# State loop of a two-layer kernel: eight term buffers, B made first, the FFN's rounding at the softplus, scalings and C copies spread over the states

## The chip, the cores and the metric

One Trainium2 chip, all 8 cores. Each core runs the same program on its own data: a core pair shares one of four sequences of 1024 tokens, and each core of the pair owns 512 of them. The cores exchange nothing. The metric is the device time in microseconds (us) of the slowest core; less is better.

## The reference

Two layers on x of shape 4 x 1024 x 128. Layer 0 is banded attention plus a top-2-of-8 mixture of experts. Layer 1, where the change lies, is a state-space branch plus a feed-forward (FFN) branch whose operands are rounded to FP4 by blocks of 16:

```python
xn = layernorm(x)
# state-space branch: 256 channels, 16 states
xs, res = split(xn @ W_in, 2)
u = silu(conv(xs) + conv_b)                   # 4 taps
dt_raw, Bm, Cm = split(u @ W_x)               # 64, 16, 16
delta = clip(softplus(dt_raw @ W_dt + b_dt), 0.001, 0.1)
dA  = exp(delta[..., None] * A)               # A = -exp(A_log)
dBu = delta[..., None] * u[..., None] * Bm[:, :, None, :]
h_t = dA_t * h_{t-1} + dBu_t ;  y_t = sum_n h_t[:, n] * C_t[n]
branch1 = (y + u * D) * silu(res) @ W_out
# FFN branch
h = silu(q(xn) @ q(w_gate).T) * (q(xn) @ q(w_up).T)
branch2 = q(h) @ q(w_down).T                  # q: scale by block maximum, round to the FP4 grid, scale back
out = x + branch1 + branch2
```

## The kernel before

All is one hand-ordered program: every engine has its own list of instructions, and semaphores tie the lists together (`wait_ge` before an instruction, `then_inc` after one). An engine never overtakes its own list.

Channels lie on the partitions, as two groups g of 128, and time on the free axis, as two halves h of 512. The other core's half of the sequence (h = 0, the prefix) is needed only for the state that it leaves behind; the own half (h = 1) is needed in full. So the state loop has `STEPS` = 32 steps k, two for each of the 16 states n.

* Steps 0 to 15 (the prefix). For each g, VectorE's `carry` (L1394 to L1399) multiplies a 128x512 decay with a 128x512 input term and sums it into one column of `carried`. The decay is the exponential of a sum of step sizes (`suffix`, made by VectorE's scan at L1372), taken by ScalarE in `decay` (L685 to L694) into PSUM bank g; there is one bank per group, so ScalarE may write the next decay only after VectorE has used the last (`h_s`).
* Steps 16 to 31 (the own half). VectorE's `scan` (L1401 to L1406) runs the recurrence, `times_c` (L1408 to L1412) multiplies by C, and TensorE adds the products up in PSUM (`add`, L1059 to L1062).

The input term dBu (L533) is GpSimd's (POOL's): `du` times the row of B for this state, both in SBUF. B is computed by TensorE (`states_in_out`, L989 to L994), copied out of PSUM by VectorE (L1387), written to DRAM by SyncE (L428) and read back broadcast to 128 partitions, one DMA per step (L434) into eight buffers `bs`. The terms have four buffers per group (`RING` = 4): POOL may write the term of step k only when `carry` k - 4 is done.

Before the loop, TensorE makes the raw step sizes (`step`, L982 to L987), then transposes the quantised own tokens (L1021), then B. VectorE adds the bias (`step_raw`, L1353), ScalarE takes exp and ln (`softplus`, L652 to L660), and VectorE's `prefix_sizes` (L1366 to L1373) does for each g: clip (L1358), suffix scan (L1372), `du` = delta * u (L1363).

Other work is hung into the loop at fixed steps by constants at L1477 to L1480. On VectorE: the FFN's gating and block scales after step 2, `step_raw(1)` after 3, `own_sizes` (two clips L1358, two `du` L1363) after 6 (`SIZE_AT`), and `hidden_rounded` (four instructions: L298, L299, L300, L1430, each on a 128x704 tile in SBUF) after 5 and 6 (`ROUND_AT`). On POOL: the scaling before rounding after steps 4 and 5 (`SCALED_AT`, L540) and the one after rounding after steps 8 and 9 (`UNSCALED_AT`, L540), which waits for the rounding (`grid_r`). On ScalarE: `softplus(1)` after the decays of step 4 (`SOFTPLUS_AT`), the four copies of `c_parts` (L696 to L705, the own half's B and C and their bfloat16 parts) after those of step 8 (`C_AT`), and `hq_turned` (L707 to L711), the copies of the turned FFN rows, after those of steps 11 to 14 (`DOWN_AT`). TensorE's list behind the copies is: two matmuls that subtract the bfloat16 parts (L1052), then after the last copy (`bc_r` 3) u * D into PSUM (L1085, four passes), two spreads of C (L1057), and only then the transposes (L1070) for which `hq_turned(0)` waits.

Of the kernel before, what the change touches and what calls it, by code (L numbers as in the profile page):

```python
# [7 lines left out]
F32 = mybir.dt.float32  # L8
# [13 lines left out]
N = 1024  # L22
TILES = N // P
HALF = N // 2
# [11 lines left out]
DI, NST, DTR, TAPS = 256, 16, 64, 4  # L36
# [6 lines left out]
R_MAX = R_VALID + 1  # L43
K_QK = R_MAX
K_ALL = R_MAX + 3
RING = 4
B_RING = 8
STEPS = 2 * NST

# [1 line left out]
def program(nc, x, key_edges, prefix_on, Wqkv, bqkv, Wout, bout, wrT_d, w1T_d, w2T_d, W_in, W_inT, conv_k, conv_b, W_x, W_xT,  # L51
# [8 lines left out]
    with ExitStack() as ctx:  # L60
# [49 lines left out]
        ks = [sb(f"ks{s}", [P, HPS, NPAD], BF16) for s in range(2)]  # L110
# [6 lines left out]
        bcp = sb("bcp", [96, HALF], BF16)  # L117
        x_in = sb("x_in", [P, TILES, P])
        xn0 = sb("xn0", [P, TILES, P])
# [20 lines left out]
        with ExitStack() as sec:  # L140
            bc = sb("bc", [96, N], F32, sec)
# [86 lines left out]
        def piece(flat, k):  # L228
            return flat[:, k * HALF:(k + 1) * HALF]
# [1 line left out]
        suffix = [piece(w1flat, g) for g in range(2)]  # L231
        second = w1flat[:, 2 * HALF:]
        hs = [[piece(second, 2 * g + j) for j in range(2)] for g in range(2)]
        hc = [[piece(second, 4 + 2 * g + j) for j in range(2)] + [piece(w2flat, RING + g)] for g in range(2)]
        bs = [piece(q[:, :, :].rearrange("p h n -> p (h n)").bitcast(F32), k) for q in qs for k in range(B_RING // 2)]
        dBu = [[piece(t[:, :, :].rearrange("p i d -> p (i d)"), j) for t in (x_in, xn0) for j in range(RING // 2)],
               [piece(w2flat, j) for j in range(RING)]]

        ps = ctx.enter_context(nc.psum_tensor("ps", [P, 8, 512], F32))

        def bank(i, n=1):
            return ps[:, i:i + n, :].rearrange("p a b -> p (a b)")
# [300 lines left out]
        def _(act):  # L543
# [149 lines left out]
                after(act, "h_s", 2 * (k - 1) + g + 1)  # L693
                act.activation(decays(g), delta[:, g, HALF:N] if h else suffix[g], ACT.Exp, scale=A_s[:, g, n:n + 1]).then_inc(S["dA_r"], 1)  # L694

            def c_parts():  # L696

                act.wait_ge(S["bc_p"], 2)
                act.copy(bc[:, HALF:N], bank(4)[0:96, :]).then_inc(S["bc_r"], 1)
                act.wait_ge(S["bc_r"], 2)  # L700
                act.copy(bch[0][:, :], bc[:, HALF:N]).then_inc(S["bh_r"], 1)
                act.wait_ge(S["bc_p"], 3)
                act.copy(bch[1][:, :], bank(4)[0:96, :]).then_inc(S["bh_r"], 1)
                act.wait_ge(S["bc_p"], 4)
                act.copy(bcp[:, :], bank(4)[0:96, :]).then_inc(S["bc_r"], 1)  # L705

            def hq_turned(i):  # L707
                act.wait_ge(S["hqT_p"], i + 1)
# [8 lines left out]
            for k in range(STEPS):  # L717
                for g in range(2):
                    decay(k, g)
                if k == SILU_AT:  # L720
                    for i in range(2):
                        hidden_gate(i)
                    for g in range(2):
                        conv_out(g, 1)
                    for i in range(2, OWN):
                        hidden_gate(i)
                if k == SOFTPLUS_AT:
                    softplus(1)
                if k == C_AT:
                    c_parts()  # L730
                if k in DOWN_AT:
                    hq_turned(DOWN_AT.index(k))
            for g in range(2):
# [4 lines left out]
        def _(pe):  # L738
# [243 lines left out]
            def step(h):  # L982
                pe.wait_ge(S["u_r"], 2 * h + 2)
                for g in range(2):
                    for i in range(2):
                        t = pe.matmul(bank(4 - 2 * h + g), wdx_s[:, i, g * P:(g + 1) * P], u[:, i, h * HALF:(h + 1) * HALF], start=(i == 0), stop=(i == 1))
                    t.then_inc(S["dt_p"], 1)  # L987

            def states_in_out(h):  # L989

                rows = (NST, 96)[h]
                for g in range(2):
                    t = pe.matmul(bank(4 * h)[0:rows, :], wbc_in[:, g, :, :].rearrange("p r c -> p (r c)")[:, 0:rows], u[:, g, h * HALF:(h + 1) * HALF],
                                  start=(g == 0), stop=(g == 1))  # L994
                t.then_inc(S["bc_p"], 1)
# [10 lines left out]
                conv(g, 0)  # L1006
            turn(1, 1)
            pe.wait_ge(S["o_c"], 2 * SETS)
            step(0)

            def ffn_gate(i):
# [8 lines left out]
            for i in range(OWN):  # L1020
                t = pe.transpose(bank(6)[:, i * P:(i + 1) * P], xq[:, i, :], ident[:, :])  # L1021
            t.then_inc(S["xqT_p"], 1)
            pe.wait_ge(S["xn1_r"], 1)
            states_in_out(0)
            pe.wait_ge(S["xqT_r"], 1)
            for i in range(2):
                ffn_gate(i)
# [81 lines left out]
        def _(dve):  # L1109
# [239 lines left out]
            def step_raw(h):  # L1349
                for g in range(2):  # L1350
                    dve.wait_ge(S["dt_p"], 2 * h + g + 1)

                    dve.tensor_scalar(delta[:, g, h * HALF:(h + 1) * HALF], bank(4 - 2 * h + g), bdt_s[:, g:g + 1], 20.0, ALU.add, ALU.min).then_inc(S["z_r"], 1)  # L1353
# [6 lines left out]
            def times_u(h, g):  # L1360
                half = slice(h * HALF, (h + 1) * HALF)
                dve.wait_ge(S["dl_r"], 2 * h + g + 1)
                dve.scalar_tensor_tensor(out=du[:, g, half], in0=delta[:, g, half], scalar=on_s[:, 0:1] if h == 0 else 1.0, in1=u[:, g, half],  # L1363
                                         op0=ALU.mult, op1=ALU.mult).then_inc(S["du_r"], 1)

            def prefix_sizes():  # L1366

                for g in range(2):
                    clipped(0, g)
                    dve.wait_ge(S["dl_r"], g + 1)  # L1370
                    later = delta[:, g, HALF - 1:0:-1]
                    dve.tensor_tensor_scan(suffix[g][:, HALF - 2::-1], later, later, 0.0, ALU.add, ALU.max).then_inc(S["sfx_r"], 1)  # L1372
                    times_u(0, g)  # L1373

            def own_sizes():
                for g in range(2):
# [3 lines left out]

            quantise(link1, own, xq_flat, tqx[:, :], amx[:, :], rix[:, :], OWN * P // BLK, 1e-12)
            dve.sem_inc(S["xq_r"], 1)
            step_raw(0)
            dve.wait_ge(S["xqT_p"], 1)
            dve.tensor_copy(xqT[:, :], bank(6)).then_inc(S["xqT_r"], 1)
            dve.wait_ge(S["bc_p"], 1)
            dve.tensor_copy(bc[0:NST, 0:HALF], bank(0)[0:NST, :]).then_inc(S["bc_r"], 1)  # L1387
            prefix_sizes()

            def terms_ready(k, g):  # L1390
# [35 lines left out]
            def hidden_rounded(k):  # L1426
                v = quarter(k)
                dve.wait_ge(S["scaled_r"], k + 1)
                rounding(link_q, v, tq[:, :])
                dve.tensor_tensor(v, v, tq[:, :], ALU.subtract).then_inc(S["grid_r"], 1)  # L1430

            for k in range(NST):
                for g in range(2):
                    carry(k, g)
                if k == RAW_AT:
                    step_raw(1)
                if k == SIZE_AT:
                    own_sizes()
                if k == SILU_AT:
                    for q in range(2):  # L1440
                        gated(2 * q)
                        gated(2 * q + 1)
                        hidden_scales(q)
                if k in ROUND_AT:
                    hidden_rounded(ROUND_AT.index(k))
            for n in range(NST):
                for g in range(2):
                    scan(n, g)
# [22 lines left out]
TURN_AT = (2, 3, 4, 5, 6, 7)  # L1471

SCATTER_FIRST, SCATTER_EVERY = 4, (3, 2)
SILU_AT, RAW_AT, C_AT, SOFTPLUS_AT, SIZE_AT = 2, 3, 8, 4, 6
SCALED_AT, ROUND_AT, UNSCALED_AT = (4, 5), (5, 6), (8, 9)
DOWN_AT = (11, 12, 13, 14)


# [54 lines left out]
```

## Time and profile before

| | |
|---|---|
| time, median of 3 runs | 359.12 us (356.68 to 359.44) |
| profiled execution: its own time | 356.87 us |
| span of its slowest core (core 5) | 355.1 us |
| spans of the eight cores | 341.1 to 355.1 us |
| busy in the span | PE 73%, DVE (VectorE) 65%, ACT (ScalarE) 45%, POOL (GpSimd) 35% |

The profile is one execution, all rows are of core 5, and times in them count from the start of its span. The profiled execution's own time has 1.8 us outside the span. PE is TensorE's matmul, PEld its weight load, SPq SyncE's DMA queue. "L1398" is line 1398 of the kernel. Brackets behind a row say how long the engine was idle before it, and what released it. "issue" is time in which the engine waited for nothing that the profile shows.

### The profile page before, as it was taken

The page shows a single profiled execution, that of the slowest core. Times are in us where ns is not written, and L with a number is a line of the kernel's source. Part 1 is how long each engine was busy: PE and PEld are TensorE (multiplying, and loading weights), DVE is VectorE, ACT ScalarE, POOL GpSimd, SP SyncE. Part 2 cuts the span into 40 slices and gives each one's busy share as a digit, 9 for nine tenths or more (in the row PEclk, how much of TensorE's full clock was granted, in tenths as well). Part 3 has the DMA queues.
Part 4 walks back from the last instruction along what each step waited for, and adds up shares of the span by engine and source line. Part 5 has one row for each costly group of instructions (what it writes and reads, how often), then busy time and mean ns, then how long its engine had stood idle before and what let it go on. Part 6 is the DMA issues. An engine that isn't in the chain of part 4 may idle for free.

```text
span 355.1 us, 5662 instructions; the slowest of 8 cores (341.1 to 355.1 us)
## 1 busy us (share of the span) xinstructions
PE 258.5 (73%) x2005; PEld 164.4 (46%) x2005; DVE 229.3 (65%) x471; ACT 160.2 (45%) x242; POOL 125.0 (35%) x140
## 2 busy tenths in 40 slices
PE   0791466996989999998998998966500738756565
PEld 0460244674757777776676884423100324222222
DVE  2468477992255333357815577557678479999994
ACT  2260066466254444410366544648652784343450
POOL 7300554100000000024433000069955999976500
PEclk9996555699699999999999999996855596999999
DMA  6876731978325111021100000098300455400001
GB/s 167 222 221 108 187 113 54 322 178 233 78 44 100 31 30 31 30 61 39 34 20 24 10 2 0 4 182 180 79 32 3 132 115 107 122 1 1 0 0 30
DMA packets 25267, 29.53 MB, mean 83 GB/s; under 512 B 4640, under 2 KB 18400, under 8 KB 24408
## 3 DMA queue, kind: packets, MB, share of 16 engines
q1 hardware_dynamic: 23800, 26.88, 30.9%
q0 software_dynamic: 1024, 2.10, 1.9%
q8 instruction: 16, 0.26, 0.3%
q10 hardware_dynamic: 416, 0.20, 0.3%
q14 instruction: 11, 0.09, 0.1%
HBM read 23.01 MB, written 6.06 MB: 82 GB/s over the span
## 4 chain that ended last, share of the span: by engine, by line
PE 46%; DVE 17%; DMA 10%; issue 10%; SPq 7%; ACT 7%; POOL 1%; DVEq 0%; ACTq 0%; POOLq 0%
PE ps L946 8%; DVE w1T L1406 5%; PE ps L960 4%; SPq L389 4%; PE ps L867 3%; PE ps L830 3%; PE ps L851 3%; DMA sres<-sorted_x_d 3%; DMA qs<-q_parts_d 3%; PE ps L835 3%; PE ps L853 3%; DVE negmax L1253 2%; PE ps L953 2%; PE ps L1062 2%; PE ps L979 2%
## 5 line engine op out<-in xcount | busy, mean ns | idle before, releaser
L607 ACT ACTIVATE pt<-ps 128x1024 f32<-128x1024 f32 x32 | 32.3, 1023 | 31.4 <-PE ps L853 31.4
L522 POOL DMA_INDIRECT x_in<-sorted_y_d,slot x8 | 7.7, 961 | 104.4 <-DMA sorted_y_d<-sres 93.4
L533 POOL TENSOR_TENSOR w2T<-du,qs 128x512 f32<-128x512 f32 x32 | 40.9, 1278 | 0.0
L1253 DVE TENSOR_REDUCE negmax<-ps 128x4 f32<-128x768 f32 x32 | 29.8, 954 | 13.7 <-issue 4.8
L694 ACT ACTIVATE ps<-delta,A_s 128x512 f32<-128x512 f32 x32 | 22.1, 691 | 31.9 <-DVE w1T L1406 31.6
L1062 PE MATMUL ps<-w1T,ident 128*128 128x512 f32 x44 | 23.5, 660 | 16.6 <-DVE w1T L1412 16.6
L533 POOL TENSOR_TENSOR x_in<-du,qs 128x512 f32<-128x512 f32 x16 | 20.5, 1282 | 42.3 <-DMA qs<-b_d 39.3
L851 PE MATMUL ps<-mask_k,identb 128*128 128x256 bf16 x128 | 33.0, 290 | 3.2 <-DVE negmax L1253 3.2
L853 PE MATMUL ps<-qs,ks 76*128 76x128 bf16 x256 | 32.8, 228 | 0.0
L694 ACT ACTIVATE ps<-w1T,A_s 128x512 f32<-128x512 f32 x32 | 21.1, 686 | 19.0 <-DVE carried L1398 18.6
L830 PE MATMUL ps<-ks,qs 73*64 73x192 bf16 x256 | 21.3, 309 | 10.5 <-DMA qs<-q_parts_d 5.2
L508 POOL DMA_INDIRECT sorted_x_d<-xn,slot x16 | 15.7, 980 | 35.7 <-DVE slot L1218 25.3
L853 PEld LDWEIGHTS ps<-qs,ks 76*128 76x128 bf16 x256 | 26.5, 103 | 2.4
L1321 DVE TENSOR_TENSOR by_turns<-by_turns,ps 128x352 f32<-128x352 f32 x23 | 12.0, 522 | 19.9 <-PE ps L946 19.8
L867 PE MATMUL ps<-pt,vaug 128*32 128x128 f32 x512 | 22.1, 292 | 2.0 <-ACT pt L607 2.0
L946 PE MATMUL ps<-w1T,delta 128*128 x64 | 21.7, 464 | 1.3 <-ACT att L611 1.1
L1062 PEld LDWEIGHTS ps<-w1T,ident 128*128 128x128 f32 x44 | 8.0, 200 | 29.7 <-DVE w1T L1412 26.5
L533 POOL TENSOR_TENSOR xn<-du,qs 128x512 f32<-128x512 f32 x16 | 20.3, 1268 | 3.9 <-DVE w1T L1406 3.9
L830 PEld LDWEIGHTS ps<-ks,qs 73*64 73x64 bf16 x256 | 13.1, 134 | 17.8 <-issue 10.1
L1406 DVE TENSOR_TENSOR_SCAN w1T<-ps,carried,w2T 128x512 f32<-128x512 f32 x16 | 20.3, 1267 | 0.0
L960 PE MATMUL ps<-w2T,by_turns 128*128 x138 | 19.2, 275 | 0.0
L641 ACT ACTIVATE by_turns<-ps 128x352 f32<-128x352 f32 x23 | 10.7, 464 | 18.3 <-PE ps L946 18.3
(265 smaller groups left out, 553.6 us busy)
## 6 DMA issues: line engine op xcount, KB each, us to landing
qs<-b_d SPq DMA_DIRECT2D x32, 256.0 KB, 4.6
w1T<-in_w1T SPq DMA_DIRECT2D x2, 1408.0 KB, 11.8
ks<-k_parts_d SPq DMA_DIRECT2D x36, 72.0 KB
qs<-q_parts_d SPq DMA_DIRECT2D x12, 192.0 KB
sorted_x_d<-zeros SPq DMA_DIRECT2D x1, 1472.0 KB, 8.6
w2T<-in_w2T SPq DMA_DIRECT2D x2, 512.0 KB, 15.0
sorted_y_d<-u SPq DMA_DIRECT2D x4, 256.0 KB, 2.3
k_parts_d<-w1T SPq DMA_DIRECT2D x3, 288.0 KB, 3.0
```

The lines of the kernel that those rows point to most:

```text
L533: pool.tensor_tensor(dBu[g][k % RING], du[:, g, h * HALF:(h + 1) * HALF], bs[k % B_RING], ALU.mult).then_inc(S[("dBu0_r", "dBu1_r")[g]], 1)
L607: act.activation(pt[i % 2][:, :, :, :], bank(2 * (i % 2), 2), ACT.Exp, scale=float(DH) ** -0.5).then_inc(S["p_r"], 1)
L694: act.activation(decays(g), delta[:, g, HALF:N] if h else suffix[g], ACT.Exp, scale=A_s[:, g, n:n + 1]).then_inc(S["dA_r"], 1)
L830: t = pe.matmul(o[r:r + BAND, :], qs[s % 2][0:K_QK, h, i * P + r:i * P + r + BAND], ks[s % 2][0:K_QK, h, i * P + r:i * P + r + 3 * BAND], ...
L851: pe.matmul(o, identb[:, :], mask_k[:, :], start=True, stop=False)
L853: t = pe.matmul(o[:, j * P:(j + 1) * P], ks[s % 2][0:K_ALL, h, (i + j) * P:(i + j + 1) * P], q, start=False, stop=(j == 1))
L867: t = pe.matmul(o[32 * h:32 * h + 32, (i % 4) * P:(i % 4 + 1) * P], head_block(i + j, s * HPS + h), pt[i % 2][:, h, j, :], start=False, st ...
L946: pe.matmul(bank(2 + 2 * k + t % 2)[:, 0:F], xsT(t), w1T[:, bass.ds(expert[t], 1), k, :].rearrange("p o f -> p (o f)"), start=True, stop=T ...
L960: ins = pe.matmul(bank(7 * (t % 2))[:, 0:P], hT[t % 2][0:m, c * P:(c + 1) * P], w2T[0:m, bass.ds(expert[t], 1), c, :].rearrange("p o h -> ...
L1062: pe.matmul(bank(2 + g), ident[:, :], hc[g][n % 3], start=False, stop=(n == NST - 1)).then_inc(S["y_r"], 1)
L1253: dve.tensor_reduce(negmax[:, i, :].rearrange("p (b h) -> p b h", b=2), score_rows(s, i), AX.X, ALU.max, negate=True).then_inc(S["max_r"], 1)
L1406: dve.tensor_tensor_scan(hs[g][n % 2], decays(g), dBu[g][k % RING], carried[:, g, n:n + 1], ALU.mult, ALU.add).then_inc(S["h_s"], 1)
```

## The change

The input terms get eight buffers per group: the new ones lie in `ks`, idle by then. TensorE makes the prefix's B ahead of the raw step sizes, and VectorE copies it ahead of `step_raw(0)`; the transposes' copy stays behind `step_raw(0)`. In `prefix_sizes` the order for each g becomes clip, `du`, suffix scan. The rounding of both FFN quarters moves behind step 4, where ScalarE does the softplus. `own_sizes` moves from step 6 to 8. The four C copies go one each to steps 7, 8, 9 and 10 instead of all after 8. POOL's second pair of scalings moves from steps 8 and 9 to 9 and 11. The FFN transposes stay at 11 to 14.

```diff
-RING = 4
+RING = 8
...
+        more = [[piece(t[:, :, :].rearrange("p h n -> p (h n)").bitcast(F32), j) for j in range(4)] for t in ks]
+        dBu = [[piece(t[:, :, :].rearrange("p i d -> p (i d)"), j) for t in (x_in, xn0) for j in range(2)] + more[0],
+               [piece(w2flat, j) for j in range(4)] + more[1]]
...
-            def c_parts():
...
+            def c_part(j):
+
+                act.wait_ge(S["bc_p"], max(j + 1, 2))
+                if j == 0:
+                    act.copy(bc[:, HALF:N], bank(4)[0:96, :]).then_inc(S["bc_r"], 1)
+                elif j == 1:
+                    act.wait_ge(S["bc_r"], 2)
+                    act.copy(bch[0][:, :], bc[:, HALF:N]).then_inc(S["bh_r"], 1)
+                elif j == 2:
+                    act.copy(bch[1][:, :], bank(4)[0:96, :]).then_inc(S["bh_r"], 1)
+                else:
+                    act.copy(bcp[:, :], bank(4)[0:96, :]).then_inc(S["bc_r"], 1)
...
-                if k == C_AT:
-                    c_parts()
+                if k in C_AT:
+                    c_part(C_AT.index(k))
...
             def states_in_out(h):
 
+                pe.wait_ge(S["u_r"], 2 * h + 2)
...
             pe.wait_ge(S["o_c"], 2 * SETS)
+            states_in_out(0)
             step(0)
...
-            pe.wait_ge(S["xn1_r"], 1)
-            states_in_out(0)
             pe.wait_ge(S["xqT_r"], 1)
...
                 for g in range(2):
                     clipped(0, g)
-                    dve.wait_ge(S["dl_r"], g + 1)
+                    times_u(0, g)
                     later = delta[:, g, HALF - 1:0:-1]
                     dve.tensor_tensor_scan(suffix[g][:, HALF - 2::-1], later, later, 0.0, ALU.add, ALU.max).then_inc(S["sfx_r"], 1)
-                    times_u(0, g)
...
+            dve.wait_ge(S["bc_p"], 1)
+            dve.tensor_copy(bc[0:NST, 0:HALF], bank(0)[0:NST, :]).then_inc(S["bc_r"], 1)
             step_raw(0)
             dve.wait_ge(S["xqT_p"], 1)
             dve.tensor_copy(xqT[:, :], bank(6)).then_inc(S["xqT_r"], 1)
-            dve.wait_ge(S["bc_p"], 1)
-            dve.tensor_copy(bc[0:NST, 0:HALF], bank(0)[0:NST, :]).then_inc(S["bc_r"], 1)
...
-                if k in ROUND_AT:
-                    hidden_rounded(ROUND_AT.index(k))
+                if k == SOFTPLUS_AT:
+                    hidden_rounded(0)
+                    dve.wait_ge(S["grid_r"], 1)
+                    hidden_rounded(1)
...
-SILU_AT, RAW_AT, C_AT, SOFTPLUS_AT, SIZE_AT = 2, 3, 8, 4, 6
-SCALED_AT, ROUND_AT, UNSCALED_AT = (4, 5), (5, 6), (8, 9)
+SILU_AT, RAW_AT, C_AT, SOFTPLUS_AT, SIZE_AT = 2, 3, (7, 8, 9, 10), 4, 8
+SCALED_AT, UNSCALED_AT = (4, 5), (9, 11)
 DOWN_AT = (11, 12, 13, 14)
```

## Rows read from the trace of the kernel before

**Rows 1.** Page, part 1: busy time of each engine
```profile
PE 258.5 (73%) x2005; PEld 164.4 (46%) x2005; DVE 229.3 (65%) x471; ACT 160.2 (45%) x242; POOL 125.0 (35%) x140
```
**Rows 2.** Windows: stretch, length, busy PE, PEld, DVE, ACT, POOL, clock, DMA
```profile
291.43:347.66 56.23, 37.22 (x84) 14.36 (x84) 56.23 (x64) 23.74 (x34) 36.02 (x30) 0.94 0.16 40
```
**Rows 3.** Chain that ended last, 221 to 235 us: start, length, engine, tile, line
```profile
221.52 3.67 PE ps L986 x8
...
225.63 1.83 PE ps L993 x4
...
227.49 0.69 DVE bc L1387
...
228.24 1.60 DMA b_d<-bc
...
229.86 4.36 DMA qs<-b_d
...
234.36 1.27 POOL x_in L533
```
**Rows 4.** Timeline of DVE, 228 to 242 us: start, length, line, operation
```profile
228.71 0.43 DVE L1358 TENSOR_SCALAR delta<-delta 128x512 f32<-128x512 f32 x1 [0.55 <-ACT delta L660]
229.17 1.22 DVE L1372 TENSOR_TENSOR_SCAN w1T<-delta 128x511 f32<-128x511 f32 x1
230.31 0.73 DVE L1363 SCALAR_TENSOR_TENSOR du<-delta,on_s,u 128x512 f32<-128x512 f32 x1
...
241.79 0.69 DVE L1398 CUSTOM_DVE_ANT_0 w2T<-ps,w2T 128x512 f32<-128x512 f32 x1 [0.52 <-POOL w2T L533]
```
**Rows 5.** Timeline of DVE, 254 to 264 us
```profile
254.36 0.69 DVE L1398 CUSTOM_DVE_ANT_0 w2T<-ps,w2T 128x512 f32<-128x512 f32 x1
...
259.30 0.69 DVE L1398 CUSTOM_DVE_ANT_0 x_in<-ps,x_in 128x512 f32<-128x512 f32 x1 [4.24 <-ACT ps L694]
...
260.52 0.52 DVE L298 TENSOR_SCALAR tq<-hb 128x704 int32<-128x704 int32 x1
...
262.57 0.89 DVE L1430 TENSOR_TENSOR hb<-hb,tq 128x704 f32<-128x704 f32 x1
```
**Rows 6.** Timeline of POOL, 254 to 268 us
```profile
254.88 1.27 POOL L533 TENSOR_TENSOR xn<-du,qs 128x512 f32<-128x512 f32 x1
...
263.54 1.39 POOL L540 TENSOR_TENSOR hb<-hb,amax 128x704 f32<-128x704 f32 x1 [3.72 <-DVE hb L1430]
264.88 1.44 POOL L533 TENSOR_TENSOR x_in<-du,qs 128x512 f32<-128x512 f32 x1
266.29 1.44 POOL L533 TENSOR_TENSOR w2T<-du,qs 128x512 f32<-128x512 f32 x1
```
**Rows 7.** Timeline of DVE, 265 to 268 us: second clip and first du of `own_sizes`
```profile
265.13 1.48 DVE L1358 TENSOR_SCALAR delta<-delta 128x512 f32<-128x512 f32 x1
266.53 1.75 DVE L1363 SCALAR_TENSOR_TENSOR du<-delta,u 128x512 f32<-128x512 f32 x1
```
**Rows 8.** Chain that ended last, 272 to 283 us
```profile
272.38 1.30 ACT ps L694 x2
...
276.93 0.59 ACT bcp L705
...
277.56 3.78 PE ps L1085 x4
...
282.86 0.37 ACT hqT L710
```
**Rows 9.** Timeline of DVE, 279 to 285 us: `carry` of steps 10, 11, 12
```profile
279.81 0.69 DVE L1398 CUSTOM_DVE_ANT_0 xn<-ps,xn 128x512 f32<-128x512 f32 x1 [0.26 <-ACT ps L694]
...
281.38 0.69 DVE L1398 CUSTOM_DVE_ANT_0 xn<-ps,xn 128x512 f32<-128x512 f32 x1 [0.26 <-ACT ps L694]
...
284.13 0.69 DVE L1398 CUSTOM_DVE_ANT_0 x_in<-ps,x_in 128x512 f32<-128x512 f32 x1 [1.44 <-ACT ps L694]
```
**Rows 10.** Windows of 275 to 282 us, columns as in rows 2
```profile
275.00:282.00 7.00, 5.66 (x9) 1.92 (x10) 3.25 (x11) 4.97 (x8) 7.00 (x7) 0.50 0.44 143
```

More of the change, by code:

```diff
@@ L233, in program @@
         hs = [[piece(second, 2 * g + j) for j in range(2)] for g in range(2)]
-        hc = [[piece(second, 4 + 2 * g + j) for j in range(2)] + [piece(w2flat, RING + g)] for g in range(2)]
+        hc = [[piece(second, 4 + 2 * g + j) for j in range(2)] + [piece(w2flat, 4 + g)] for g in range(2)]
         bs = [piece(q[:, :, :].rearrange("p h n -> p (h n)").bitcast(F32), k) for q in qs for k in range(B_RING // 2)]
-        dBu = [[piece(t[:, :, :].rearrange("p i d -> p (i d)"), j) for t in (x_in, xn0) for j in range(RING // 2)],
-               [piece(w2flat, j) for j in range(RING)]]
+        more = [[piece(t[:, :, :].rearrange("p h n -> p (h n)").bitcast(F32), j) for j in range(4)] for t in ks]
+        dBu = [[piece(t[:, :, :].rearrange("p i d -> p (i d)"), j) for t in (x_in, xn0) for j in range(2)] + more[0],
+               [piece(w2flat, j) for j in range(4)] + more[1]]
         ps = ctx.enter_context(nc.psum_tensor("ps", [P, 8, 512], F32))
@@ L694, in decay @@
                 act.activation(decays(g), delta[:, g, HALF:N] if h else suffix[g], ACT.Exp, scale=A_s[:, g, n:n + 1]).then_inc(S["dA_r"], 1)
-            def c_parts():
[L698 to L705, printed above, removed]
+            def c_part(j):
[9 more added lines that the diff above has]
+                    act.copy(bcp[:, :], bank(4)[0:96, :]).then_inc(S["bc_r"], 1)
             def hq_turned(i):
```

## The prediction

> **What bounds the kernel now.** I read the page's busy shares first, then the chain that ended last, then the timeline of each engine inside the stretch that the change touches. The shares say little here: no engine is above 73% [rows 1]. The chain says more. From 291.43 to 347.66 us, the scans of the own half, VectorE is busy 56.23 of 56.23 us [rows 2]. The change touches no instruction of that stretch, so it is a block of fixed length, and the time of the kernel moves by exactly as much as the first scan moves. The question is what lies ahead of it, from 221.5 to 291.4 us. Here the limit changes hands:
>
> * 221.5 to 242 us: B's way is on the chain: step sizes 3.67, then B 1.83, VectorE's copy 0.69, the DMA to DRAM 1.60, and 4.36 until the broadcast row lands, so that POOL starts at 234.36 [rows 3]. Then POOL's terms, 1.27 us each and 1.23 from one start to the next, set the pace; the sixth `carry` waits 0.52 us for its term [rows 4].
> * From 255.0 us (`carry` 4 done: 254.36 plus 0.61, the distance of two carries) the softplus on ScalarE holds VectorE until 259.30 [rows 5]. Then come the rounding and the sizes on VectorE. POOL, out of work, waits 3.72 us for the rounding [rows 6].
> * Then ScalarE: the C copies, and from step 9 a loop of decay and carry that takes 281.38 - 279.81 = 1.57 us a step [rows 9]. Step 12 begins at 284.13; from there the transposes pace it.
>
> **The lock that decides.** A clip at 228.71 takes 0.43 us and a `du` at 230.31 takes 0.73 [rows 4]; POOL has not begun then. The same clip beside POOL takes 1.48, the same `du` 1.75 [rows 7]. Laid beside POOL's rows [rows 6], the order is strict. POOL's term of 264.88 ends at 266.32, and the clip ends 0.3 us later; POOL's next term (266.29, but 1.44 long instead of 1.27, so it was held too) ends at 267.73, and `du` ends 0.55 us behind that. So the two engines take turns by whole instructions: each such VectorE instruction first waits for the POOL instruction in progress (1.23 us if another always stands ready, 1.34 for L540 by the start of its successor), then holds POOL for its own data: 0.27 for a clip, 0.55 for `du`. `carry` (one input in PSUM) is 0.69 with POOL at work and is not touched. The Trainium skill (SBUF — State Buffer, section "SBUF: two separate sides") states this as a lock: a VectorE instruction that uses both of its ports, or has two SBUF inputs, and a GpSimd one exclude each other for a whole instruction. The trace agrees for both kinds (1.48 against 0.43, 1.75 against 0.73).
>
> **The change, part by part.**
>
> 1. *B first.* TensorE does B's 1.83 us ahead of the step sizes. B's row lands at about 230.2 instead of 234.2, but the step sizes, the bias, exp, ln and the clip come 1.8 us later (all one chain). Clip 0 starts at 228.71 + 1.8 = 230.5, `du` 0, now ahead of the scan, ends at 231.7. POOL no longer waits for the row but for `du`.
> 2. *Order of the prefix sizes.* VectorE goes on from `du` 0 into the suffix scan (both inputs in SBUF, 1.22 us), and POOL's first term becomes free in the same moment. No row shows a scan beside POOL. Bounds: if it does not lock, the sequence is clip 1 at 232.8, `du` 1 ending at 233.95, POOL's second term at 234.05 instead of 235.59: 1.55 gained. If it does, POOL's term 0 runs from 232.85 to 234.05, clip 1 ends at 234.3, `du` 1 at 235.05, scan 1 then holds until 236.15, and term 1 starts at 236.2: 0.6 lost. The nearest row is `du` [rows 7], which has two SBUF inputs as well, so I take +0.6, and everything up to step 4 moves by that, since POOL's terms pace it. (By the skill's rule above, two SBUF inputs are enough for the lock, and the sum is this +0.6.)
> 3. *Ring of eight.* Up to step 8 POOL was never held by the ring of four. With eight, and with the second scalings at 9 and 11, it has terms to make without a pause. The gain is nothing by itself, as VectorE waits for POOL only in the first three steps. The price is in 4.
> 4. *Rounding at the softplus.* In the kernel before each rounding ran beside an idle POOL: four instructions, 260.52 to 263.46, with 0.52 for L298 and L299 and 0.89 for L300 and L1430 [rows 5]. Now all eight start at 255.0 (plus the shift of 2), with POOL busy on step 7. L298 and L299 are of the clip's kind (704 elements: 0.37 of data each), L300 and L1430 of `du`'s (0.73). Waits: the first 1.15 (the rest of the term of 254.88), six times 1.23, once 1.34 (L540 at step 9): 9.9. Data: 2 x (0.37 + 0.37 + 0.73 + 0.73) = 4.4. Sum 14.3 us. Lower bound, no lock: 5.8. Since each of POOL's terms stands ready (step 12 needs only `carry` 4), I take 14.3. The softplus hides only 4.3 of it. Step 5 begins 14.3 us after the mark at 255.0 instead of 4.3.
> 5. *Steps 5 to 8.* Three steps of 1.57 plus 0.3 for the first C copy, and the two carries of step 8: 6.3. Mark + 20.6.
> 6. *Sizes at step 8.* POOL is at step 12 and still has work, so all four wait: 1.15 + 3 x 1.23, data 2 x 0.27 + 2 x 0.55: 6.5 (4.3 before: 264.60 to 268.88). Lower bound, no lock: 2.3. Mark + 27.1.
> 7. *C copies.* The first three are hidden beside VectorE's sizes. The last stands on ScalarE behind the decays of step 10, which wait for the first carry of step 9: 0.7 + 1.30 for two decays [rows 8] + 0.6 = 2.6. Mark + 29.8. Spreading them spares the 3.4 us for which step 9 waited before, but opens another wait. The transposes of step 11 lie on TensorE behind u * D and the two spreads. From the end of the last copy (276.93 + 0.59) to `hq_turned(0)` at 282.86 it is 5.3 us, 3.78 of them u * D [rows 8]. Before, steps 9 to 11 lay in between; now the decays of one step do. ScalarE waits at mark + 31, is released at + 35.1, copies 0.55 and makes the decay of step 12 in 0.7: + 36.4. POOL's two scalings are done by then (+ 11.6 and + 19.3).
> 8. *From step 12 on* the cadence of transposes, decays and scans is that of before; terms for the scans are there (B's own-half row leaves at + 18.7, POOL needs it at + 33).
>
> Step 12 began at 284.13, which is mark + 29.2 [rows 9]. Now it is mark + 36.4: 7.3 later, plus 0.6: **7.9 us slower**. Against the profiled execution that is 356.87 + 7.9 = 364.8. The median of the runs shown is 2.25 above that execution, so for a median I forecast 359.12 + 7.9 = 367.0 us.
>
> **The rivals.**
>
> *A. The other side: the lock hardly bites.* The same sum without waits at the port: step 5 at mark + 5.85, step 8's carries done at + 12.2, sizes 4.3 as before, step 12 at + 25.6: 3.6 earlier, and the prefix 1.55 earlier: 5.1 gained, 354.0. The change would then do what it looks like: fill the softplus hole. The lock costs 2.15 + 8.5 + 2.2 = 12.9 in my sum; the sign turns where less than 5 of these 12.9 are real, about 0.4 us per instruction. For it: POOL might be held by something that I don't see (a late row of B). Against it: rows 7, and no wait of POOL for a row after its first.
>
> *B. Lock, but not for the scans.* The prefix gains 1.55 instead of losing 0.6: 7.3 - 1.55 = 5.7 slower, 364.9. For it: no row shows a scan beside POOL, and its pace (1.22 us for 511 elements) is not that of `du`.
>
> *C. TensorE at its high clock for u * D.* Before, the stretch had 0.50, that is the lower level of 1.2 GHz, after a long stretch with hardly a matmul [rows 10]. At full clock the eight passes of the step sizes took 3.67 [rows 3], so four take 1.84, not 3.78: about 2 less with u * D, 2.8 with the spreads and transposes: 5.1 slower, 364.2. Against it: TensorE idles as long as before.
>
> *D. Turns unfairly taken*, two POOL instructions to one of VectorE: up to 9.9 + 4.8 more, 380 and beyond. Rows 7 speak against it.
>
> **Chances.** Forecast 0.46, A 0.13, B 0.20, C 0.08, D 0.03; 0.05 for partial effects of the lock that end within 1%, and 0.05 for others on the slow side. A measurement of this kernel can tell about 1% from no change. Faster by over 1%: 0.13; within: 0.06; slower: 0.81. Range 360.5 to 370.0: it holds the forecast, B and C with the 2.8 us spread of the runs, and leaves out A and D. Cases of the other sign are few, so no second range is needed.
>
> **What would show it.** L298, L299, L300 and L1430 at 1.5 to 2.0 us instead of 0.52 and 0.89, and POOL's terms between them at 1.4 to 2.0; VectorE without idle time from 255 to about 270; the gap before step 12's carry about 4.5 us, released by ScalarE behind L1070; the first `carry` at about 236.4, the sixth about 0.6 later than 241.79 (B: 1.5 earlier). Wrong it is if the rounding takes under 8 us, or if VectorE does not wait ahead of step 12, or if the scans no longer run at 3.5 us a state without a pause.

## The result, and the profile after

The changed kernel takes 362.24 us (median of 10 runs, 358.93 to 366.09) against 357.63 us before (median of 10, 356.27 to 359.44). The ratio is 1.0106, with a 95% interval of 1.0072 to 1.0141: slower, by about 3.8 us. Ratios and intervals here and below are of the fast runs alone, while medians and ranges also count runs in which the cores of one die had a lower granted clock (four of the ten of the changed kernel). The forecast was slower by 7.9 us. The direction and the place were right and the size was twice too large.

All rows of after are of core 1, the slowest of its profiled execution (span 357.9 us, 359.59 us in all). Its lines are numbered a little differently (L1358 is L1361, L1363 is L1366, L1372 is L1375, L298 to L300 are one higher, L1430 is L1432, L1398 is L1400).

The page's first part hardly differs from [rows 1]: VectorE and POOL are busier, and do the same work.

```profile
PE 254.5 (71%) x2005; PEld 162.7 (45%) x2005; DVE 238.6 (67%) x471; ACT 159.6 (45%) x242; POOL 130.9 (37%) x140
```

VectorE's timeline of the prefix sizes, to be held against [rows 4]: first group's clip, `du`, scan, then the second clip.

```profile
229.22 0.43 DVE L1361 TENSOR_SCALAR delta<-delta 128x512 f32<-128x512 f32 x1 [2.13 <-ACT delta L661]
229.68 0.75 DVE L1366 SCALAR_TENSOR_TENSOR du<-delta,on_s,u 128x512 f32<-128x512 f32 x1
230.35 1.22 DVE L1375 TENSOR_TENSOR_SCAN w1T<-delta 128x511 f32<-128x511 f32 x1
231.48 1.43 DVE L1361 TENSOR_SCALAR delta<-delta 128x512 f32<-128x512 f32 x1
```

POOL's timeline beside it, first two terms.

```profile
230.52 2.10 POOL L534 TENSOR_TENSOR x_in<-du,qs 128x512 f32<-128x512 f32 x1 [36.78 <-DVE du L1366]
233.78 2.13 POOL L534 TENSOR_TENSOR w2T<-du,qs 128x512 f32<-128x512 f32 x1 [1.16 <-DVE du L1366]
```

POOL is released by `du` and no longer by the DMA [rows 3], but its first two terms take 2.10 and 2.13 us instead of 1.27: each stands behind a suffix scan. The second clip takes 1.43 instead of 0.43: it stands behind POOL's term. So the scan does lock, as the prediction had taken it when it chose +0.6.

VectorE's timeline from the carry of step 4 on ([rows 5] in the kernel before): five of the eight instructions of the rounding.

```profile
254.03 1.56 DVE L299 TENSOR_SCALAR tq<-hb 128x704 int32<-128x704 int32 x1
255.62 1.48 DVE L300 TENSOR_SCALAR tq<-tq 128x704 f32<-128x704 f32 x1
257.13 1.83 DVE L301 SCALAR_TENSOR_TENSOR hb<-hb,tq 128x704 f32<-128x704 f32 x1
259.00 1.84 DVE L1432 TENSOR_TENSOR hb<-hb,tq 128x704 f32<-128x704 f32 x1
...
265.87 1.83 DVE L1432 TENSOR_TENSOR hb<-hb,tq 128x704 f32<-128x704 f32 x1
```

POOL in the same time ([rows 6]): terms that take 1.27 us alone.

```profile
256.68 1.54 POOL L534 TENSOR_TENSOR x_in<-du,qs 128x512 f32<-128x512 f32 x1
258.18 1.91 POOL L534 TENSOR_TENSOR w2T<-du,qs 128x512 f32<-128x512 f32 x1
260.05 1.90 POOL L534 TENSOR_TENSOR x_in<-du,qs 128x512 f32<-128x512 f32 x1
```

The pattern is the one forecast: 0.52 has become 1.5, 0.89 has become 1.83, and POOL is held by each. The Trainium skill (SBUF — State Buffer, section "SBUF: two separate sides") speaks of a lock for a whole instruction against a VectorE instruction with two SBUF inputs; by POOL's 2.10 us above, that holds for the suffix scan as well. The rounding lasts from 254.03 to 267.6. ScalarE was ready with step 5's decays long before and waits:

```profile
257.52 1.30 ACT L695 ACTIVATE ps<-w1T,A_s 128x512 f32<-128x512 f32 x2
268.34 1.30 ACT L695 ACTIVATE ps<-w1T,A_s 128x512 f32<-128x512 f32 x2 [9.52 <-DVE carried L1400]
```

VectorE's timeline, the sizes at step 8 ([rows 7]) and the first carry of step 12 ([rows 9]):

```profile
273.68 1.87 DVE L1361 TENSOR_SCALAR delta<-delta 128x512 f32<-128x512 f32 x2
275.47 3.42 DVE L1366 SCALAR_TENSOR_TENSOR du<-delta,u 128x512 f32<-128x512 f32 x2
...
286.83 0.69 DVE L1400 CUSTOM_DVE_ANT_0 ks<-ps,ks 128x512 f32<-128x512 f32 x1 [3.45 <-ACT ps L695]
```

Before the change, step 12 waited 1.44 us [rows 9], and the long wait stood ahead of step 9 (core 5):

```profile
278.24 0.69 DVE L1398 CUSTOM_DVE_ANT_0 x_in<-ps,x_in 128x512 f32<-128x512 f32 x1 [3.36 <-ACT ps L694]
```

And what lies behind the wait of 3.45 us ([rows 8]), TensorE's and then ScalarE's timeline:

```profile
281.39 3.37 PE L1088 MATMUL ps<-u,through_D 128*128 128x512 f32 x4 [5.50 <-ACT bcp L708]
284.60 0.60 PE L1060 MATMUL ps<-bcp,sel 96*128 96x512 bf16 x2
285.04 0.49 PE L1073 MATMUL ps<-ident,hb 128*128 128x128 f32 x3
```
```profile
280.77 0.57 ACT L708 CAST bcp<-ps 96x512 bf16<-96x512 f32 x1
...
285.57 0.37 ACT L713 COPY hqT<-ps 128x256 f32<-128x256 f32 x1 [3.03 <-PE ps L1073]
```

The hole of 3.36 us that lay ahead of step 9 before the change now lies ahead of step 12, with 3.45. The scans run as before, and the way from the first scan to the end of the span is unchanged: 63.8 us on the mean of the cores in both. All of the loss lies ahead of it: 4.5 us on the mean of the cores (table below), against 3.8 us by the ratio of the times, whose interval reaches from 2.6 to 5.0 us.

Since cores reach this stage at different times, I compare stretches inside each core, read from the timelines: from the end of the prefix's second SiLU (L650, the start of the chain in rows 3) to the mark (end of the carries of step 4), from there to the first carries of steps 5 and 12, and the whole way to the first scan. Means over the eight cores, in us:

```
                          SiLU->mark  mark->5  mark->12  12->scan  SiLU->scan
before                        32.9       4.3      28.7      7.3       68.9
changed                       33.4      13.3      32.8      7.3       73.4
e1 ring 4                     33.5       9.8      30.8      8.1       72.4
e2 copies at 5                33.5      13.2      29.1     10.4       73.0
e3 POOL held                  33.2       6.1      28.8      7.6       69.6
e4 old prefix order           33.4      13.2      32.9      8.0       74.4
e5 e2+e3, transposes at 8     33.1       6.1      26.2      7.4       66.7
e6 prefix part only           32.8       4.3      28.8      7.3       68.9
e7 e2, 50 idle matmuls        33.1      13.1      29.1     10.2       72.4
e8 C spread only              32.7       4.3      28.9      7.5       69.0
e9 e2, 70 idle matmuls        33.2      13.2      29.2      7.4       69.8
e10 changed, 14 idle matmuls  33.4      13.3      31.1      7.3       71.8
e11 e5, held at 7             33.4       8.0      25.6      7.4       66.4
e12 rounding part only        33.5      13.2      34.0      7.7       75.2
```

### The profile page after: what moved, and what is told of

It reads as the page before. It is cut to its first block and busy times, and to the rows that moved or that the text cites. A ratio compares the mean times of both kernels' runs of the same rounds, so it can differ in the third digit from the quotient of the medians.

```text
span 357.9 us, 5657 instructions; the slowest of 8 cores (349.2 to 357.9 us)
## 1 busy us (share of the span) xinstructions
PE 254.5 (71%) x2005; PEld 162.7 (45%) x2005; DVE 238.6 (67%) x471; ACT 159.6 (45%) x242; POOL 130.9 (37%) x140
## 5 line engine op out<-in xcount | busy, mean ns | idle before, releaser
L534 POOL TENSOR_TENSOR ks<-du,qs 128x512 f32<-128x512 f32 x32 | 41.0, 1309 | 0.0
L534 POOL TENSOR_TENSOR x_in<-du,qs 128x512 f32<-128x512 f32 x8 | 11.9, 1483 | 36.8 <-DVE du L1366 36.8
L534 POOL TENSOR_TENSOR w2T<-du,qs 128x512 f32<-128x512 f32 x16 | 22.6, 1415 | 1.2 <-DVE du L1366 1.2
L1408 DVE TENSOR_TENSOR_SCAN w1T<-ps,carried,ks 128x512 f32<-128x512 f32 x16 | 19.8, 1295 | 0.0
```

The costliest lines, as they stand in the source:

```text
L534: pool.tensor_tensor(dBu[g][k % RING], du[:, g, h * HALF:(h + 1) * HALF], bs[k % B_RING], ALU.mult).then_inc(S[("dBu0_r", "dBu1_r")[g]], 1)
L1408: dve.tensor_tensor_scan(hs[g][n % 2], decays(g), dBu[g][k % RING], carried[:, g, n:n + 1], ALU.mult, ALU.add).then_inc(S["h_s"], 1)
```

## The experiments

Twelve kernels in three groups. The kernel before was run beside each group: 358.01 us median for e1 to e4, 358.14 for e5 to e8, 358.78 for e9 to e12. Ratios are to it.

### e1: the changed kernel with four buffers

```diff
-RING = 8
+RING = 4
```

> The changed kernel with four term buffers per group again. Lock theory: POOL may make no term of step 9 before the carry of step 5, so it has only four instructions left to put between the eight of the rounding; the rounding takes 2.9 + 4 x 1.2 + 2.9 = 10.6 us instead of 13.3 (median of the cores), and the first scan comes 2.7 us earlier than in the changed kernel, 70.7 us behind the prefix's last SiLU instead of 73.4. Rival (the rounding is slow for another reason, such as where its tiles or the new buffers lie, and POOL's lead has no part in it): if the ring does not matter the rounding stays at 13.3; if the buffers in ks matter it falls to 5.8.

Ratio 1.0072 (1.0030 to 1.0113), 360.59 us: by the time alone it can't be told from the changed kernel, so the stages decide. The rounding takes 9.8 us instead of 13.3 (10.6 expected). VectorE's timeline of core 2, second rounding, and POOL's beside it:

```profile
259.33 1.47 DVE L299 TENSOR_SCALAR tq<-hb 128x704 int32<-128x704 int32 x1
260.84 0.53 DVE L300 TENSOR_SCALAR tq<-tq 128x704 f32<-128x704 f32 x1
261.40 0.89 DVE L301 SCALAR_TENSOR_TENSOR hb<-hb,tq 128x704 f32<-128x704 f32 x1
262.32 0.89 DVE L1432 TENSOR_TENSOR hb<-hb,tq 128x704 f32<-128x704 f32 x1
```
```profile
258.51 1.91 POOL L534 TENSOR_TENSOR w2T<-du,qs 128x512 f32<-128x512 f32 x1
263.97 1.27 POOL L534 TENSOR_TENSOR x_in<-du,qs 128x512 f32<-128x512 f32 x1 [3.55 <-DVE carried L1400]
```

The last three instructions have their old durations in the moment in which POOL has run out of buffers. The deeper ring brings 3.5 us of the collision. The rest comes from the place: with four buffers, too, POOL has terms to make in the first part of this stretch, and the rounding takes 9.8 us where it takes 5.8 beside an idle POOL (e3). The new buffers are not the reason for that rest, since e1 does not use them. The first scan comes only 1.0 us earlier on the mean and not 2.7. On all eight cores the step with the sizes (first carry of 8 to that of 9) takes 7.4 us instead of 6.4, probably since they meet POOL at another point of its term, and on two cores steps 12 to 15 took 3 us longer. That second effect is taken up at e7.

### e2: all C copies at step 5

```diff
-                if k in C_AT:
-                    c_part(C_AT.index(k))
+                if k == C_AT:
+                    for j in range(4):
+                        c_part(j)
...
-SILU_AT, RAW_AT, C_AT, SOFTPLUS_AT, SIZE_AT = 2, 3, (7, 8, 9, 10), 4, 8
+SILU_AT, RAW_AT, C_AT, SOFTPLUS_AT, SIZE_AT = 2, 3, 5, 4, 8
```

> The changed kernel with all four C copies behind the decays of step 5, where ScalarE waits 9 us for the rounding. Theory (the hole of 3.4 us ahead of step 12 is the last C copy plus u * D, the spreads and the first transposes): the hole shrinks to the 0.6 us of the transposes' own cadence, the other steps lose 0.3, and the first scan comes 3 us earlier than in the changed kernel. Rival (the hole is the wait for POOL's scaling or for the transposes themselves): hole and time stay.

Ratio 1.0079 (1.0040 to 1.0119), 361.30 us. Step 12 does come 3.6 us earlier, so the hole is what it was said to be, but the first scan gains only 0.4: steps 12 to 15 now take 2.9 us each instead of 1.9. TensorE's timeline of core 0 at step 12, with its window:

```profile
278.41 1.62 PE L1083 MATMUL ps<-wdT,hqT 128*128 128x128 f32 x6 [15.45 <-ACT hqT L714]
279.83 0.85 PE L1074 MATMUL ps<-ident,hb 128*128 128x128 f32 x3
```
```profile
278.00:284.00 6.00, 4.55 (x18) 3.73 (x18) 3.28 (x12) 3.57 (x10) 6.00 (x6) 0.50 0.44 106
```

The granted clock is 0.50, the 1.2 GHz level. The same six matmuls take 0.91 in the changed kernel, where u * D runs just ahead of them. So the clock was low where u * D no longer ran ahead, and my expectation had not foreseen that; e9 tests whether it is the cause.

### e3: POOL held beside the rounding

```diff
-                    if k in at:
-                        q = at.index(k)
+                    for q in [q for q, step in enumerate(at) if step == k]:
                         v = blocks(quarter(q))
-                        pool.wait_ge(S[ready], q + 1)
+                        pool.wait_ge(S[ready], 2 if ready == "grid_r" else q + 1)
...
-SCALED_AT, UNSCALED_AT = (4, 5), (9, 11)
+SCALED_AT, UNSCALED_AT = (4, 5), (6, 6)
```

> The changed kernel with POOL held: both scalings after the rounding stand behind step 6 and wait for both roundings, so that POOL is idle beside the rounding. Lock theory: the eight instructions take 5.8 us (0.52, 0.53, 0.89, 0.89 twice), then POOL's terms of steps 7 and 8 are late (0.5 us of wait each); first scan 5.6 us earlier than in the changed kernel, 67.8 us behind the SiLU, some 1 us earlier than before the change. Rival (the rounding is slow for another reason): 13.3 stays, and POOL's lateness makes it slower than the changed kernel.

Ratio 0.9978 (0.9936 to 1.0019), 357.42 us. The eight instructions take 5.8 to 6.2 us. VectorE's timeline of core 4, first rounding, and POOL's:

```profile
254.07 0.88 DVE L299 TENSOR_SCALAR tq<-hb 128x704 int32<-128x704 int32 x1
254.99 0.53 DVE L300 TENSOR_SCALAR tq<-tq 128x704 f32<-128x704 f32 x1
255.55 0.89 DVE L301 SCALAR_TENSOR_TENSOR hb<-hb,tq 128x704 f32<-128x704 f32 x1
256.47 0.89 DVE L1431 TENSOR_TENSOR hb<-hb,tq 128x704 f32<-128x704 f32 x1
```
```profile
260.42 2.73 POOL L540 TENSOR_TENSOR hb<-hb,amax 128x704 f32<-128x704 f32 x2 [5.85 <-DVE hb L1431]
```

The work is the same and so are the rounding's tiles; only POOL is idle. That is 7.2 us of 13.3, and it is the lock. The first scan gains 3.8 us, less than the 5.6 expected, as POOL's pace comes in behind. The rival is out.

### e4: the old order in the prefix

The `du` stands behind the suffix scan again, B stays first.

```diff
                     clipped(0, g)
-                    times_u(0, g)
+                    dve.wait_ge(S["dl_r"], g + 1)
                     later = delta[:, g, HALF - 1:0:-1]
                     dve.tensor_tensor_scan(suffix[g][:, HALF - 2::-1], later, later, 0.0, ALU.add, ALU.max).then_inc(S["sfx_r"], 1)
+                    times_u(0, g)
```

> The changed kernel with the old order in the prefix sizes (clip, suffix scan, du); B stays first. Theory (the scan locks like a du): in either order POOL's second term cannot run before about 4.7 us behind the ln; it moves by +0.3 us or less, and the time is the same as the changed kernel's. Rival (the new order gains a start, and the lock of the scan is small): undoing it costs 1.1 us.

Ratio 1.0111 (1.0059 to 1.0162), the changed kernel's. SiLU to mark is 33.4 in both. The order of the prefix sizes is worth nothing, as each order puts a scan across one of POOL's first terms. Here POOL's first term comes first and the second scan waits. VectorE's timeline of core 0:

```profile
233.43 2.18 DVE L1375 TENSOR_TENSOR_SCAN w1T<-delta 128x511 f32<-128x511 f32 x1
```

That is 2.18 us instead of 1.22. The first scan of the own half comes 1.0 us later than in the changed kernel; that lies in steps 12 to 15 of three cores (see e7) and not in the prefix.

### e5 and e11: the parts put together

e5 is e3 with the copies of e2 and the transposes' copies earlier:

```diff
-DOWN_AT = (11, 12, 13, 14)
+DOWN_AT = (8, 9, 10, 11)
```

e11 is e5 with POOL held one step later:

```diff
-SCALED_AT, UNSCALED_AT = (4, 5), (6, 6)
+SCALED_AT, UNSCALED_AT = (4, 5), (7, 7)
```

> POOL held beside the rounding (as e3), the four C copies behind the decays of step 5 (as e2), and the FFN transposes' copies at steps 8 to 11, so that the first of them lie beside the sizes of step 8. Theory: the rounding keeps its 5.8 to 6.2 us, the hole ahead of step 12 (4.3 us of waiting in e3) goes, and the first scan comes at 65 us behind the SiLU instead of 68.9 before the change: ratio to before 0.989. Rival (POOL, held for 6 us, is the limit from then on at 2.45 us a step): the first scan at 68 us, ratio 0.998.

> e5 with POOL held one step later, behind the terms of step 7. Lock theory: two more of POOL's instructions lie beside the rounding, 5.8 + 2 x 1.1 = 8 us; POOL is two terms further and its waits later in the loop (1.6 us ahead of step 12, 0.5 a term at the end) go. First scan within 1 us of e5's 66.4 behind the SiLU. Rival (POOL's pace alone counts): 2 us earlier than e5.

e5: ratio 0.9858 (0.9780 to 0.9936), 353.87 us. e11: 0.9873 (0.9809 to 0.9937), 354.21 us. Both beat both kernels. e5's first scan is at 66.7 and not at 65, because POOL, held for 5.85 us, is late afterwards. VectorE's timeline of core 1 in e5, steps 12 and 15 and the first scan:

```profile
279.20 0.69 DVE L1400 CUSTOM_DVE_ANT_0 ks<-ps,ks 128x512 f32<-128x512 f32 x1 [1.60 <-POOL ks L534]
...
285.36 0.69 DVE L1400 CUSTOM_DVE_ANT_0 ks<-ps,ks 128x512 f32<-128x512 f32 x1 [0.53 <-POOL ks L534]
286.58 1.28 DVE L1408 TENSOR_TENSOR_SCAN w1T<-ps,carried,x_in 128x512 f32<-128x512 f32 x1 [0.53 <-POOL x_in L534]
```

e11's rounding takes 8.0 us, as the count of two more POOL instructions says, and the first scan lies 0.3 from e5's. I had expected POOL's waits later in the loop to go. They stay: on core 1 step 12 waits 1.60 us for its term, as in e5, and the first scan 0.52. From here on POOL's terms are the limit, whichever way they are shared out.

### e6, e8 and e12: one part of the change each, on the kernel before

The edits are lines of the change itself, on the kernel before. e6, B first and `du` ahead of the scan:

```diff
             pe.wait_ge(S["o_c"], 2 * SETS)
+            states_in_out(0)
             step(0)
...
                     clipped(0, g)
-                    dve.wait_ge(S["dl_r"], g + 1)
+                    times_u(0, g)
...
-                    times_u(0, g)
```

e8, with `c_part` in place of `c_parts`:

```diff
-SILU_AT, RAW_AT, C_AT, SOFTPLUS_AT, SIZE_AT = 2, 3, 8, 4, 6
+SILU_AT, RAW_AT, C_AT, SOFTPLUS_AT, SIZE_AT = 2, 3, (7, 8, 9, 10), 4, 6
```

e12, with the ring's new buffers and both roundings behind step 4:

```diff
-RING = 4
+RING = 8
...
-SCALED_AT, ROUND_AT, UNSCALED_AT = (4, 5), (5, 6), (8, 9)
+SCALED_AT, UNSCALED_AT = (4, 5), (9, 11)
```

> The kernel before with only B made first and du ahead of the suffix scan. Theory: first carry 14.7 us behind the SiLU on every core, where before it is 13.1 to 17.7 with the landing of the broadcast row (mean 14.6); the mean of the first scan stays within 0.3 us of before, and the slowest cores gain 1 to 3. Rival (the part is a loss on all cores): 0.6 us later on the mean, as the prediction had it.

> The kernel before with only the C copies spread over steps 7 to 10. Theory: the wait of 3.4 us ahead of step 9 goes, 0.3 to 0.6 us a step come back for each copy, and a hole opens ahead of step 12, since only one step lies between the last copy and the copies of the transposes: 5.3 - 1.3 - 0.3 = 3.5 us. First scan within 0.7 us of before. Rival (spreading is a gain of its own): first scan 2 to 3 us earlier.

> The kernel before with the eight term buffers, both roundings at the softplus and POOL's second scalings at steps 9 and 11; B, sizes and C copies as before. Lock theory: step 5 begins 13.3 us behind the mark instead of 4.3, the 5.9 us of rounding behind it go, the sizes of step 6 take 5.1 to 6.5 instead of 4.3: 4 us slower, which is the whole of the change's loss. Rival (the loss comes from the moved sizes and C copies): within 1 us of before.

e6: ratio 0.9967 (0.9929 to 1.0005). Its mean is that of before, but the cores agree. From the SiLU to the first carry, cores 0 to 7 in us:

```
before  13.2 16.1 17.7 13.2 13.1 14.3 16.1 13.1
e6      14.7 14.7 14.7 14.7 14.7 14.7 14.7 14.7
```

On cores 0, 3, 4 and 7 of the kernel before, the broadcast row was hardly late: POOL began 11.7 to 11.9 us behind the SiLU, about when the second `du` ended. On the others the row came later, on core 2 by 4.6 us. B first takes the row off the path, and that is a gain of 1.4 to 3.0 us on cores 1, 2 and 6. It costs the first four about 1.5 us: B's matmuls now stand ahead of the step sizes (the first clip starts 9.17 us behind the SiLU instead of 7.33), and the second clip, behind POOL's term, takes 1.43 us instead of 0.43. POOL's first term in e6, core 1:

```profile
230.76 2.10 POOL L533 TENSOR_TENSOR x_in<-du,qs 128x512 f32<-128x512 f32 x1 [36.78 <-DVE du L1363]
```

e8: ratio 1.0009 (0.9974 to 1.0044). The wait ahead of step 9 is gone, and VectorE's timeline of core 1 shows it back ahead of step 12:

```profile
283.81 0.69 DVE L1400 CUSTOM_DVE_ANT_0 x_in<-ps,x_in 128x512 f32<-128x512 f32 x1 [3.95 <-ACT ps L694]
```

e12: 362.53 us (median of 4 runs) against 358.78, with no interval; the stages carry the argument. Step 12 comes 5.3 us later than before, more than in the full change (4.1). So the moved rounding with the deeper ring is the whole loss, and the other parts win back 1.2 us at step 12. Which of them does was not tested.

### e7, e9 and e10: TensorE's clock

e7 adds idle matmuls to e2, in the 15 us in which TensorE waits there; e9 has 70 of them. e10 adds 14 to the changed kernel, behind the subtraction of the C parts. What they compute is overwritten.

```diff
             down_turn(0)
+            for i in range(50):
+                pe.matmul(bank(7), identb[:, :], zerob[:, :].unsqueeze(1).broadcast_to([P, 4, P]), start=True, stop=True)
```

> e2 (C copies behind step 5) with 50 matmuls of 512 columns on zeros behind the first transposes, results unused, in the stretch in which TensorE waits 15 us there. In e2 steps 12 to 15 take 2.9 us each at a granted clock of 0.50, in the changed kernel 1.9 at the full one. Theory (clock): with the matmuls 1.9 us a step again, the first scan 3 us earlier than in e2, 70 us behind the SiLU. Rival (the longer steps come from the order of the copies on ScalarE or from POOL): they stay at 2.9.

> e7 with 70 idle matmuls instead of 50. In e7 they ended 4.1 us before the FFN matmuls of step 12, the granted clock was back at 0.50 by then, and the steps stayed at 2.9 us. Theory (clock): 70 of them, 0.22 us each, end at about the time of the first FFN matmul; the clock stays high, steps 12 to 15 take 1.9 us, and the first scan comes at 69.5 to 70 us behind the SiLU, 2.5 earlier than in e7. Rival (the order of the copies or POOL sets 2.9): no change.

> The changed kernel with 14 idle matmuls of 512 columns on TensorE in the 5.5 us between the second subtraction of the C parts and the last C copy. Theory (clock): u * D takes 1.9 us instead of 3.4 to 3.8, the hole ahead of step 12 shrinks from 3.4 to 1.2 us, and on no core do the steps 12 to 15 take 2.9 us; the first scan comes 2 to 2.5 us earlier than in the changed kernel, ratio to before 1.003 to 1.006, and the spread of its times shrinks. Rival (the hole is not TensorE's): no change or, by the matmuls in the way, slower.

e7: ratio 1.0068 (1.0028 to 1.0109), and steps 12 to 15 stay at 2.9 us. Taken alone that speaks for the rival, but the matmuls ended 4.1 us too early, and the clock had fallen again. TensorE's timeline of core 0 in e7:

```profile
263.95 10.96 PE L1094 MATMUL ps<-zerob,identb 128*128 128x512 bf16 x50
279.01 1.62 PE L1083 MATMUL ps<-wdT,hqT 128*128 128x128 f32 x6 [4.11 <-ACT hqT L714]
```

In e9, core 0, they reach up to step 12:

```profile
265.52 15.27 PE L1094 MATMUL ps<-zerob,identb 128*128 128x512 bf16 x70
280.67 0.91 PE L1083 MATMUL ps<-wdT,hqT 128*128 128x128 f32 x6
```

0.91 instead of 1.62, 1.9 us a step on all cores, and the ratio goes from 1.0068 to 0.9975 (0.9934 to 1.0015). That settles the clock as the cause of e2's long steps.

e10: ratio 1.0036 (1.0005 to 1.0068). TensorE's timeline of core 3:

```profile
283.98 1.95 PE L1090 MATMUL ps<-u,through_D 128*128 128x512 f32 x4
```

u * D takes 1.95 instead of 3.4 to 3.8, the hole is 2.06 us instead of 3.45 (1.2 expected), and the first scan comes 1.7 earlier. That the spread of the times would shrink, as I had expected, is not shown (356.79 to 371.60). In the changed kernel's profiled execution steps 12 to 15 took 1.9 us on all eight cores, in e1's and e4's, with the same list on TensorE, up to 2.9 on some. TensorE's timeline of core 2 in e1:

```profile
277.92 3.78 PE L1088 MATMUL ps<-u,through_D 128*128 128x512 f32 x4 [6.50 <-ACT bcp L708]
283.90 1.62 PE L1082 MATMUL ps<-wdT,hqT 128*128 128x128 f32 x6 [0.71 <-ACT hqT L714]
```

In these runs, with TensorE idle for 5.5 to 6.5 us ahead of u * D, the clock was up again behind it on some cores and not on others, and a core where it was not lost 3 us. The gap alone is not the reason. In the kernel before TensorE idled only 0.67 us ahead of u * D, and all eight cores had 1.9. But e12 has that same short gap, and its core 0 lost 3.1 us all the same, while the others had 1.9. TensorE's timeline of core 0 in e12:

```profile
274.25 3.78 PE L1086 MATMUL ps<-u,through_D 128*128 128x512 f32 x4 [0.67 <-ACT bcp L706]
280.24 1.62 PE L1080 MATMUL ps<-wdT,hqT 128*128 128x128 f32 x6 [0.71 <-ACT hqT L712]
```

What decides it from core to core stays open, and so does its part in the spread of the changed kernel's times.

## Why the prediction was right in its mechanism and wrong in its size

Core 1 of after against the sum of the prediction, in us from the mark:

```
                                    forecast  measured
4  rounding                            14.3      13.6
5  steps 5 to 8                         6.3       6.1
6  sizes                                6.5       5.1
7  carry, decays, last C copy           2.6       2.5
7  u * D, spreads, transposes           5.3       4.2
7  copies and decay of step 12          1.3       1.3
   mark to step 12                     36.4      32.8
   the same before (core 5)            29.2      29.2
```

* **What bounds it** held. The first scan sets the end; the stretch behind it is 63.8 us before and after.
* **Parts 1 and 2** (B first, order, +0.6): the size held, 33.4 from the SiLU to the mark against 32.9 on the mean, +0.5. But that mean hides a spread which the prediction, made from core 5 alone, could not see: in e6 the first carry comes about 1.5 us later than before on cores 0, 3, 4 and 7, 0.4 later on core 5, and 1.4 to 3.0 earlier on cores 1, 2 and 6, where the row had been late.
* **Part 3** (the ring is worth nothing and feeds the lock) held; e1 shows it.
* **Part 4** (14.3) was mis-sized by 0.7 to 1.4: it measured 13.6 or 12.9, depending on where POOL stands in its term. The turns were counted rightly. The length of a turn was not: from one rounding instruction to the next it is 1.51 or 1.87 us where I had 1.60 and 1.96. The data times worked out from element counts were 0.09 too long each.
* **Part 6** (6.5) was mis-sized by 1.4: it measured 5.1. I laid a wait of 1.15 us ahead of the first clip, by analogy with part 4; POOL's term happened to end there, and the two clips take 1.87 together.
* **Part 7** (5.3) was mis-sized by 1.1: it measured 4.2. The interval was copied from a core on which TensorE's granted clock stayed at 0.50 until behind the first transposes, and in the changed kernel it came up during u * D (3.37, then 0.60 and 0.49 for the rest). Core 5 was not typical: over the eight cores of before, the same interval is 4.55 to 5.35 us, core 5 has the longest, and it alone has its first transposes at 0.84 instead of 0.49 to 0.51. After, it is 4.2 to 4.8. So about 1.1 of rival C's 2.8 us came true. I had put C aside because TensorE idles as long as before, which was misread: right ahead of u * D it idles 5.50 us instead of 0.67, and the clock came up nevertheless. Why is open.
* **The sum.** This is the step that failed: the terms up to step 12 were too long by 3.6 us together, half of the 7.3. Nearly all of it is the sizes (1.4), the interval behind the last C copy (1.1) and the rounding (0.7). All erred on the same side, and where a wait had to be guessed I had taken the upper end. In a difference of two long sums (36.4 - 29.2) such errors weigh much: 10% of the first is half of the result.
* **Rivals.** A (the lock hardly bites) is out by the rows of the rounding and by e3. B (no lock on scans) is out by POOL's 2.10 and the scan's 2.18 in e4. C came true in part. D (unfair turns) is out: one POOL instruction stands ahead of each of VectorE's.
* **The level.** 1.5 us of the 4.8 between 367.0 and 362.24 is the first three runs of before, whose median lay above that of ten.

## What to carry to other kernels

Before moving work into an idle stretch of one engine, look at what the engine that shares its port does there, and at what the change lets it do there: a deeper buffer can turn its pauses, in which the work ran unhindered, into a full lane. In this stretch one whole instruction of the other engine had to be counted for each of VectorE's; take the first wait as anything from nothing to one instruction. Where TensorE works in short bursts behind a gap, check the durations behind each gap after moving one, on every core, since a saved wait can come back as a low clock (e2: 3.6 us won at step 12, 3.1 lost again by the first scan). u * D directly ahead of the path's bursts helped on all eight cores of the changed kernel, but not on all of e1, e4 and e12. And before copying an interval out of one core's trace, look at the other cores for how far it varies.

## What the runs showed of the hardware that was not expected

* The lock holds for a `tensor_tensor_scan` whose two inputs are the same SBUF tile, both ways: POOL's term of 1.27 us took 2.10 (changed kernel), the scan of 1.22 us took 2.18 (e4). The prediction had taken this side without a row for it.
* A pair of contending instructions costs less than the sum of both alone: 1.51 us for L300 (0.53 alone) with a POOL term (1.27 alone), 1.87 for L301 (0.89 alone).
* The granted clock was 0.50 again by the FFN matmuls that came 4.1 us behind the end of 50 back-to-back matmuls (e7, 1.62 us for six), and 1.00 where they followed 70 such matmuls directly (e9, 0.91 us). About 3 us of steps 12 to 15 hang on it.
